# An attention and expert block on one core: gates folded into two matrices, a longer ScalarE share, and another order of the opening transfers

## The chip, the core and the metric

The kernel runs on one core of a Trainium2 chip. It drives five engines by hand: TensorE (PE) multiplies matrices, VectorE (DVE) and ScalarE (ACT) do elementwise work, GpSimd (POOL) does elementwise work and indexed transfers, and SyncE (SP) issues the other transfers. Each engine runs its own list of instructions in order, and semaphores tie the lists together. The metric is the device time of one execution in microseconds (us), the median over runs.

## What is computed

The input is x, 32 sequences of 256 tokens with 128 features. The reference, cut down:

```
mod = silu(c) @ wmod                      # per sequence: sa, ca, ga, sb, cb, gb
ga, gb = sign * max(|.|, 0.25)            # gates, one row of 128 per sequence
h = layernorm(x) * (1 + ca) + sa
q, k, v = h @ w_q.T, h @ w_k.T, h @ w_v.T # 32, 32 and 128 features
sq, sk = elu_plus_one(q), elu_plus_one(k)
local  = causal_linear_attention(sq, sk, v) / clip(denominator)
memout = (sq @ memory) / clip(sq @ memory_norm)
x = x + ga * ((g * memout + (1 - g) * local) @ w_o.T)
h = layernorm(x) * (1 + cb) + sb
x = x + gb * top2_of_8_experts(h)         # 128 -> 512 -> gelu -> 128
```

## The kernel before

**Stages.** The work is cut into 64 tiles of 128 tokens; a pair is two sequences, four tiles, and there are 16 pairs. After an opening (loads, modulation, first statistics, small matrices) come the steps of the pair stage, p = -1 to 17. In step p every engine works on up to three pairs: p, q = p - 1 and r = p - 2. Pair p is normalised, turned, projected to q, k and v and scored; pair q gets its attention products and its new x; pair r gets the second layer norm and its router logits. After steps 7, 13 and 17 a routing block, `route(g)`, chooses experts for the 6, 6 and 4 pairs so far. Then the expert loop walks 85 slots of 256 rows, and the gathered results are mixed into x and stored.

**Order.** Nothing is scheduled by a planner. Each engine has its own function `step(p, j)`, and the order of the lines in it is the order on that engine. `steps` calls it: steps -1 to 3 are written out, with extra work between them from a small table (`after`), steps 4 to 7 and 8 to 13 are hardware loops, and 14 to 17 are written out again.

**What a pair needs before the change.** `wvo` is w_v times w_o, and `memo` is the memory times w_o, both 128 wide and the same for all sequences; the gate g of the reference is already in them. PE makes V = h @ wvo (L957), the scores (L975, L976), the memory products from `memo` (L923), and the local products (L943 to L945). The first column of `memo` and of V gives the denominators. ACT scales the memory product into T1 (L510), DVE adds the scaled local product into T2 (L694), multiplies by the sequence's gate `GA` (L705) and adds x into X1 (L715); ACT copies X1 back into X (L551). DVE does both normalisations (`norm`, L647). The gate rows reach all 128 partitions through DRAM: `gate_pair` is stored to `gate_rows` (L312) and read back as a broadcast into GA (L314).

**Transfers.** All of SP's transfers go out in the order of its program: small inputs, x in eight parts, the expert weights W1 and W2 into WST, biases, the gate rows out and back, and then three stores that clear the slot rows in DRAM (`slot_rows<-zero`, L319). SP next waits for the first routing.

**Expert weights.** They are split into a high and a low half-precision part. DVE takes their maxima (`weight_bounds`, after step 1) and scales (`weight_scales`, after step 2); POOL scales, rounds and subtracts in eight pieces of 128x1024 (L424, L426, L428) during steps 3 to 6.

Of the kernel before, what the change touches and what calls it, by code (L numbers as in the profile page):

```python
# [6 lines left out]
def build_adaln_block(nc, A):  # L7
# [35 lines left out]
    LN1 = (0, 2 * PT, TILES)  # L43
# [4 lines left out]
    with ctx:  # L48
# [14 lines left out]
        mask = sb("mask", [128, 3 * TOK], f32)  # L63
# [15 lines left out]
        memo = sb("memo", [4 * DM, W], f32)  # L79
# [3 lines left out]
        rstd1 = sb("rstd1", [128, TILES], f32)  # L83
        ln1_scratch = sb("ln1_scratch", [128, 6 * TILES], f32)
# [11 lines left out]
        X1, T2, XN2, H2T = (attention(n) for n in (4, 5, 6, 7))  # L96
# [8 lines left out]
        T1 = sb("T1", [128, PT * D], f32)  # L105
# [66 lines left out]
        c_exp, g_exp, silu_ready, prep_mm = sem("c_exp"), sem("g_exp"), sem("silu_ready"), sem("prep_mm")  # L172
        mod_ready, gr_ready, w_ready = sem("mod_ready"), sem("gr_ready"), sem("w_ready")
        ln1_var, ln1_ln, ln1_exp = sem("ln1_var"), sem("ln1_ln"), sem("ln1_exp")
        bnd_ready, bnd_all, wb_ready, wb_all = sem("bnd_ready"), sem("bnd_all"), sem("wb_ready"), sem("wb_all")
        sw_ready, ws_step, ws_ready = sem("sw_ready"), sem("ws_step"), sem("ws_ready")
# [5 lines left out]
        am_ready = sem("am_ready")  # L182
        rc_link, rc_ready, t1_ready, t2_ready = sem("rc_link"), sem("rc_ready"), sem("t1_ready"), sem("t2_ready")
        x1_link, x_kept, stats_link = sem("x1_link"), sem("x_kept"), sem("stats_link")
        var_ready, ln2_ln, ln2_exp, newton_link = sem("var_ready"), sem("ln2_ln"), sem("ln2_exp"), sem("newton_link")
# [33 lines left out]
        def steps(eng, step, route, after={}):  # L219


            for p in range(-1, 4):
                step(p, p % 2)
                after.get(p, lambda: None)()

            for g, (first, last) in enumerate(((0, 2), (2, 5))):
                with eng.Fori(first, last) as n:
                    for k in range(2):
                        step(2 * n + 4 + k, k)
                route(g)  # L230
            for p in range(PAIRS - 2, PAIRS + 2):
                step(p, p % 2)
# [61 lines left out]
        def _(sp):  # L294
# [19 lines left out]
            sp.dma_start(GA[:].rearrange("p (b d) -> p b d", d=D),  # L314
                         gsc[:, 0:D].rearrange("(o b) d -> o b d", o=1).broadcast_to([128, BATCH, D])).then_inc(ga_in, 16)
# [35 lines left out]
            sp.wait_ge(ws_ready, E)  # L351
            ring(0)
            sp.wait_ge(x1_link, 2 * PAIRS - 1)
# [25 lines left out]
        def _(pool):  # L379
# [6 lines left out]
            for c in (0, 2):  # L386
                m = mask[:, c * TOK:(c + 1) * TOK]
# [679 lines left out]
```

## Time and profile before

| | us |
|---|---|
| median of 3 runs (lowest, highest) | 596.2 (594.98, 596.95) |
| the profiled execution, its own time | 596.73 |
| its span, first to last instruction | 594.8 |
| first pair's scores masked on DVE (start of step 1) | 34.23 |
| start of step 4 on DVE | 81.38 |
| end of the last routing block | 273.05 |
| busy PE / DVE / ACT / POOL | 396.8 / 486.0 / 292.2 / 342.6 |

The busy times are sums over stages with different limits. The pair stage ends where the last routing block ends, and the expert loop can't start before that.

### The profile page before, as it was taken

The page shows a single profiled execution, that of the slowest core. Times are in us where ns is not written, and L with a number is a line of the kernel's source. Part 1 is how long each engine was busy: PE and PEld are TensorE (multiplying, and loading weights), DVE is VectorE, ACT ScalarE, POOL GpSimd, SP SyncE. Part 2 cuts the span into 40 slices and gives each one's busy share as a digit, 9 for nine tenths or more (in the row PEclk, how much of TensorE's full clock was granted, in tenths as well). Part 3 has the DMA queues.
Part 4 walks back from the last instruction along what each step waited for, and adds up shares of the span by engine and source line. Part 5 has one row for each costly group of instructions (what it writes and reads, how often), then busy time and mean ns, then how long its engine had stood idle before and what let it go on. Part 6 is the DMA issues. An engine that isn't in the chain of part 4 may idle for free.

```text
span 594.8 us, 14339 instructions
## 1 busy us (share of the span) xinstructions
PE 396.8 (67%) x4176; PEld 345.7 (58%) x4177; DVE 486.0 (82%) x1075; ACT 292.2 (49%) x640; POOL 342.6 (58%) x324
## 2 busy tenths in 40 slices
PE   3543677772877828516999999999999999800000
PEld 3333556561766616414998898898888889700000
DVE  5969999988888888756888888988999999887324
ACT  1232635472677725534676676666666666500000
POOL 4000599900677716777777300687880787788672
PEclk9995655585788867656999999999999999955555
DMA  8989920000111121152655433555553455463232
GB/s 226 382 248 307 289 78 1 1 0 0 42 53 53 49 53 43 55 187 75 127 135 138 133 89 91 137 138 133 135 122 98 121 134 133 116 170 107 67 79 57
DMA packets 126012, 68.42 MB, mean 115 GB/s; under 512 B 53152, under 2 KB 121376, under 8 KB 125728
## 3 DMA queue, kind: packets, MB, share of 16 engines
q1 hardware_dynamic: 117792, 51.29, 31.4%
q0 software_dynamic: 8192, 16.79, 10.5%
q8 instruction: 13, 0.21, 0.2%
q14 instruction: 15, 0.12, 0.1%
HBM read 22.01 MB, written 34.90 MB: 96 GB/s over the span
## 4 chain that ended last, share of the span: by engine, by line
PE 34%; DVE 25%; POOL 16%; issue 12%; DMA 4%; ACT 3%; SPq 3%; DVEq 1%; ACTq 1%; POOLq 0%
POOL ROW L449 16%; PE psA L1028 14%; PE psA L1016 8%; DVE ATT L647 3%; PE psH L1016 3%; PE psV L1016 3%; DVE ATT L694 3%; DMA gate_rows<-gate_pair 2%; DVE ATT L715 2%; DVE AM L658 2%; PE psA L943 2%; DMA GA<-gate_rows 2%; ACT T L510 2%; SPq L304 2%; DVE stats L725 2%
## 5 line engine op out<-in xcount | busy, mean ns | idle before, releaser
L449 POOL DMA_INDIRECT ROW<-slot_out,POS x128 | 151.7, 1185 | 96.3 <-DMA slot_out<-VP 57.4
L438 POOL DMA_INDIRECT slot_rows<-ROW,POS x128 | 132.3, 1034 | 84.1 <-issue 70.8
L1028 PE MATMUL psA<-WST,ATT 128*128 x2040 | 134.6, 220 | 3.4 <-DVE VP L868 2.9
L1028 PEld LDWEIGHTS psA<-WST,ATT 128*128 128x128 f16 x2040 | 123.7, 98 | 10.6 <-issue 5.3
L859 DVE SCALAR_TENSOR_TENSOR ATT<-ATT,f_scales 128x1024 f16<-128x1024 f32 x85 | 109.2, 1284 | 3.0
L568 ACT ACTIVATE ATT<-psA,b1T,f_scales 128x256 f32<-128x256 f32 x172 | 83.1, 563 | 42.8 <-PE psA L1016 42.3
L857 DVE TENSOR_SCALAR ATT<-ATT,f_scales 128x1024 f16<-128x1024 f32 x85 | 64.8, 763 | 25.4 <-ACT ATT L568 25.3
L1016 PE MATMUL psA<-WT,WST 128*128 128x256 f16 x516 | 64.8, 276 | 10.0 <-DVE RT L784 3.6
L1016 PEld LDWEIGHTS psA<-WT,WST 128*128 x516 | 48.0, 99 | 19.0 <-issue 12.4
L568 ACT ACTIVATE ATT<-psV,b1T,f_scales 128x256 f32<-128x256 f32 x84 | 42.9, 561 | 32.7 <-PE psH L1016 32.7
L943 PE MATMUL psA<-VP,AM 128*128 128x129 f32 x64 | 21.4, 435 | 34.6 <-DVE AM L658 34.6
L568 ACT ACTIVATE ATT<-psH,b1T,f_scales 128x256 f32<-128x256 f32 x84 | 42.8, 567 | 0.0
L868 DVE SCALAR_TENSOR_TENSOR VP<-psA,f_scales,b2B 128x256 f32<-128x256 f32 x85 | 40.5, 478 | 1.9 <-PE psA L1028 1.9
L943 PEld LDWEIGHTS psA<-VP,AM 128*128 128x128 f32 x64 | 15.7, 302 | 43.7 <-issue 29.1
L878 DVE TENSOR_TENSOR ROW<-ROW,CW x16 | 19.6, 1222 | 25.4 <-POOL flag L456 25.3
L500 ACT ACTIVATE KT<-SIG 32x256 f32<-32x256 f32 x32 | 13.3, 414 | 45.8 <-DVE SIG L673 45.6
L1016 PE MATMUL psV<-WT,WST 128*128 128x256 f16 x252 | 35.0, 276 | 0.0
L1016 PE MATMUL psH<-WT,WST 128*128 128x256 f16 x252 | 35.0, 276 | 0.0
L424 POOL TENSOR_SCALAR WT<-WST,f_scales 128x1024 f32<-128x1024 f32 x8 | 23.6, 2948 | 12.3 <-DVE f_scales L848 11.6
L1016 PEld LDWEIGHTS psH<-WT,WST 128*128 x252 | 25.0, 99 | 3.2
L547 ACT ACTIVATE ROW<-psH 128x1024 f16 (+1 forms) x16 | 16.4, 1024 | 20.2 <-PE psH L993 20.2
L647 DVE TENSOR_SCALAR ATT<-X,mean,rstd 128x128 f32 (+1 forms) x64 | 24.5, 459 | 1.1 <-issue 0.6
(190 smaller groups left out, 743.0 us busy)
## 6 DMA issues: line engine op xcount, KB each, us to landing
slot_out<-VP SPq DMA_DIRECT2D x85, 128.0 KB
slot_rows<-zero SPq DMA_DIRECT2D x2, 3968.0 KB, 26.1
X<-in_x SPq DMA_DIRECT2D x8, 512.0 KB, 6.9
WST<-in_W SPq DMA_DIRECT2D x2, 2048.0 KB, 12.4
GA<-gate_rows SPq DMA_DIRECT2D x2, 2048.0 KB, 9.8
out<-X SPq DMA_DIRECT2D x16, 256.0 KB, 2.4
slot_rows<-zero SPq DMA_DIRECT2D x1, 2944.0 KB, 27.7
slot_rows<-ROW,POS POOLq DMA_INDIRECT x128, 2.2
```

The lines of the kernel that those rows point to most:

```text
L424: nc.gpsimd.tensor_scalar(WT[:], w, f_scales[:, n:n + 1], None, ALU.mult).then_inc(ws_step, 1)
L438: nc.gpsimd.indirect_dma_start(xg[g], bass.IndirectOffsetOnAxis(ap=POS[:, k * TILES + t:k * TILES + t + 1], axis=0), ROW[:, t * 2 * D:(t + ...
L449: nc.gpsimd.indirect_dma_start(YG[:, o:o + D], None, yg[g], bass.IndirectOffsetOnAxis(ap=POS[:, i:i + 1], axis=0)).then_inc(gathered[c % 2 ...
L568: last = nc.scalar.activation(G[:, k % 2, m * SLOT:(m + 1) * SLOT], psU[k % 2][m // 2][:, m % 2 * SLOT:(m % 2 + 1) * SLOT], ACT.Gelu, bias ...
L647: return nc.vector.tensor_scalar(out, x, mean, rstd, ALU.subtract, ALU.mult)
L857: nc.vector.tensor_scalar(GH[:, k % 2, :], G[:, k % 2, :], f_scales[:, 3:4], None, ALU.mult).then_inc(ghigh_ready, 1)
L859: nc.vector.scalar_tensor_tensor(out=GL[:, k % 2, :], in0=G[:, k % 2, :], scalar=f_scales[:, 3:4], in1=GH[:, k % 2, :], op0=ALU.mult, op1= ...
L868: nc.vector.scalar_tensor_tensor(out=halves(YR[:, k, :]), in0=halves(psD[k % 2][:, 0:SH * D]), scalar=f_scales[:, 4:5], in1=bias, op0=ALU. ...
L878: nc.vector.tensor_tensor(y, y, cw, ALU.mult).then_inc(mix_link, 1)
L943: mm(product(LOCAL, b, 0), am[:, 0:TOK], v[:, 0, :], start=True, stop=True)
L1016: last = mm(o, W1S[:, ds(e * 2 * FF + a * FF + m * 128, 128)], XT[:, k, b * SLOT:(b + 1) * SLOT], start=(c == 0), stop=(c == 2))
L1028: last = mm(psD[k % 2][:, h * D:(h + 1) * D], a[:, k % 2, i:i + TOK], W2S[:, ds(e * 2 * FF + b * FF + m * D, D)], start=(m == 0 and c == 0 ...
```

## The change

**Gates.** The gate row of a sequence is multiplied into its own copy of `wvo`, in place in GA, and into its own copy of `memo`, in a new array MEMO (32 of each 64 partitions, 16 pairs, 129 columns). The first two pairs are made on DVE from a PE broadcast; POOL makes the other 14 with three products each. PE reads V's matrix from GA. The memory matrices of a pair are copied by a transfer from MEMO into one of two buffers MR, and PE multiplies by MR.

**Recombination.** DVE makes T1 = memory product / denominator + x, and then X = local product / denominator + T1, in place. The multiplication by the gate, the addition of x, X1 and the copy back are gone.

**ScalarE.** It normalises for the first layer norm (four instructions a step, with a new array `shift1`), copies the unmasked middle block of the scores, and scales the expert weights in 16 pieces of 128x512 in steps 4 to 7. POOL keeps the rounding and the subtraction, in 16 pieces. The scale of the split is folded into the modulation.

**Opening.** The order of DVE's and SP's work changes, the first-norm statistics are made in three parts instead of two, and the weight maxima and scales come one step later.

```diff
-    LN1 = (0, 2 * PT, TILES)
+    LN1 = (0, 2 * PT, 6 * PT, TILES)
+    EARLY = 2
...
@@ block.sync @@
-            for n in range(1, 8):
+            sp.dma_start(Xv[:, 8:16, :], xt[:, 8:16, :]).then_inc(x_in[1], 16)
+            sp.wait_ge(gr_ready, 1)
+            sp.dma_start(gsc, gate_pair[:, 0:2 * D]).then_inc(gr_out, 16)
+            sp.wait_ge(gr_out, 16)
+            sp.dma_start(GA[:, 2 * EARLY * D:].rearrange("p (b d) -> p b d", d=D),
+                         gsc[2 * EARLY:, 0:D].rearrange("(o b) d -> o b d", o=1).broadcast_to([128, BATCH - 2 * EARLY, D])
+                         ).then_inc(ga_in, 16)
+            for n in range(2, 8):
...
-            sp.wait_ge(gr_ready, 1)
-            sp.dma_start(gsc, gate_pair[:, 0:2 * D]).then_inc(gr_out, 16)
-            sp.wait_ge(gr_out, 16)
...
             sp.wait_ge(zero_ready, 1)
             for g in range(GROUPS):
...
+            def memory(n, j):
+                p = 2 * n + j
+                ge(sp, mem_done, p - 1)
+                ge(sp, fold_ready, p - EARLY + 1)
+                sp.dma_start(MR[:, j, :], MEMO[:, ds(p, 1), :].rearrange("p o c -> p (o c)")).then_inc(mr_in[j], 16)
+            sp.wait_ge(w_ready, 1)
+            for j in range(2):
+                memory(0, j)
+            with sp.Fori(1, PAIRS // 2) as n:
+                for j in range(2):
+                    memory(n, j)
...
@@ block.gpsimd @@
+            for p in range(EARLY, PAIRS):
...
+                    nc.gpsimd.tensor_tensor(MEMO[h, p, 1:W], GA[h, (2 * p + b) * D:(2 * p + b + 1) * D], memo[h, :],
+                                            ALU.mult).then_inc(memo_ready, 1)
...
+                nc.gpsimd.tensor_tensor(pair, pair, wvo[:].rearrange("p (o d) -> p o d", o=1).broadcast_to([128, 2, D]),
+                                        ALU.mult).then_inc(fold_ready, 1)
...
@@ block.scalar, step @@
+                    for t in range(PT):
+                        last = nc.scalar.activation(XN[:, 1 - j, t * D:(t + 1) * D], X[:, ds((p + 1) * PT * D + t * D, D)],
+                                                    ACT.Identity, bias=shift1[:, ds((p + 1) * PT + t, 1)],
+                                                    scale=rstd1[:, ds((p + 1) * PT + t, 1)])
...
+                if weights:
+                    scale_weights(half - 2, 2 * j)
...
-                    nc.scalar.activation(X[:, ds(q * PT * D, PT * D)], X1[:], ACT.Copy).then_inc(x_kept, 1)
...
@@ block.vector, step @@
+                    ge(dve, mem_done, q + 1)
+                    inverse(MEMORY, 2 * q + 1)
+                    for c in range(PT):
+                        last = nc.vector.scalar_tensor_tensor(
+                            out=T1[:, c * D:(c + 1) * D], in0=product(MEMORY, c // 2, c % 2, 1),
+                            scalar=RC[:, 4 + c:5 + c], in1=X[:, ds(q * PT * D + c * D, D)], op0=ALU.mult, op1=ALU.add)
...
-                    nc.vector.tensor_tensor(tv, tv, gv, ALU.mult).then_inc(x1_link, 1)
...
-                    nc.vector.tensor_tensor(X1[:], X[:, ds(q * PT * D, PT * D)], T2[:], ALU.add).then_inc(x1_link, 1)
...
-            steps(dve, step, route, {-1: gates_and_scales, 0: other_statistics, 1: weight_bounds, 2: weight_scales})
+            steps(dve, step, route, {-1: scales, 0: other_statistics, 1: lambda: statistics(2), 2: last_statistics, 3: weight_scales})
...
@@ block.tensor, step @@
-                            mm(product(MEMORY, b, t), SIG[b * 64:b * 64 + DM, 1 - j, t * TOK:(t + 1) * TOK],
-                               memo[b * 64:b * 64 + DM, :], start=True, stop=True)
...
+                    ge(pe, mr_in[j], 16 * (half + 1))
+                    for b in range(2):
+                        for t in range(2):
+                            last = mm(product(MEMORY, b, t), SIG[b * 64:b * 64 + DM, j, t * TOK:(t + 1) * TOK],
+                                      MR[b * 64:b * 64 + DM, j, :], start=True, stop=True)
+                    last.then_inc(mem_done, 1)
```

Two places in the order of instructions matter to what follows. The first is SP, from the second part of x to the first transfer of the step stage. Before (X is x, WST the expert weights, b1T and b2B biases, GA the gates, WT the rows of the first expert slots):

```order
L304 DMA X<-in_x 128x8x128 x7
L306 DMA WST<-in_W 128x4096 x2
L308 DMA b1T<-in_b1T 128x32
L309 DMA b2B<-in_b 128x1024
L312 DMA gate_rows<-gate_pair 32x256
L314 DMA GA<-gate_rows 128x32x128
L319 DMA slot_rows<-zero 128x62x256 x2
L319 DMA slot_rows<-zero 128x46x256
L333 DMA_TRANSPOSE WT<-slot_rows 128x2x256 x4
```

And of the change, from the same place (MR<-MEMO are the memory matrices of pairs 0 and 1):

```order
L313 DMA gate_rows<-gate_pair 32x256
L315 DMA GA<-gate_rows 128x28x128
L320 DMA X<-in_x 128x8x128 x6
L322 DMA WST<-in_W 128x4096 x2
L324 DMA b1T<-in_b1T 128x32
L325 DMA b2B<-in_b 128x1024
L329 DMA slot_rows<-zero 128x62x256 x2
L329 DMA slot_rows<-zero 128x46x256
L366 DMA MR<-MEMO 128x129 x2
```

The gate rows have moved ahead of six parts of x and of the weights, and a transfer that PE reads in every step now stands behind the clearing stores.

The second place is PE, in step 2, the first step that has all three pairs. Before, from the last local product of pair 1 (VP is V, XN2 and H2T lie in ATT):

```order
L945 MATMUL psA<-VP,AM 128x129
L951 MATMUL psH<-ident,ATT 128x128 x4
L957 MATMUL psV<-wvo,ATT 128x128 x4
L966 MATMUL psX<-ident,ATT 128x128 x4
L975 MATMUL psA<-SIG,KT 128x256
L976 MATMUL psA<-SIG,KT 128x128
L975 MATMUL psA<-SIG,KT 128x256
L976 MATMUL psA<-SIG,KT 128x128
L986 MATMUL psQK<-wgh,HH 128x8
```

And of the change, from pair 1's memory products to the first router product:

```order
L1070 MATMUL psA<-MR,SIG 128x129 x4
L998 MATMUL psQK<-ATT,wqk 64x256 x2
L1007 MATMUL psH<-ident,ATT 128x128 x4
L1016 MATMUL psA<-VP,AM 128x129
L1017 MATMUL psA<-VP,AM 128x129
L1018 MATMUL psA<-VP,AM 128x129
L1016 MATMUL psA<-VP,AM 128x129
L1017 MATMUL psA<-VP,AM 128x129
L1018 MATMUL psA<-VP,AM 128x129
L1027 MATMUL psV<-GA,ATT 128x128 x4
L1038 MATMUL psQK<-wgh,HH 128x8
```

The transposes of the second norm (L951, now L1007) have moved ahead of the local products, and the router products ahead of the transposes of the next pair (L966, now L1055) and of the scores; in the program the memory products end a step instead of opening the next.

## Rows read from the trace of the kernel before

**Rows 1.** Stretches: us; busy PE, PEld, DVE, ACT, POOL; PE clock; DMA share, GB/s.

```profile
34.20:81.40 47.20, 27.20 (x180) 22.37 (x180) 40.59 (x104) 19.75 (x47) 15.12 (x8) 0.68 0.98 280
81.40:136.80 55.40, 40.32 (x260) 32.42 (x260) 50.94 (x133) 30.31 (x72) 35.28 (x18) 0.59 0.00 0
149.60:211.80 62.20, 48.34 (x398) 41.45 (x396) 54.01 (x199) 45.02 (x106) 46.59 (x48) 0.83 0.15 50
224.30:261.70 37.40, 21.63 (x187) 18.60 (x186) 26.87 (x101) 20.62 (x48) 28.50 (x29) 0.68 0.33 106
273.00:530.00 257.00, 237.45 (x3056) 216.38 (x3053) 225.49 (x282) 165.51 (x341) 160.32 (x145) 0.98 0.50 125
```

**Rows 2.** Timeline of SP: start and length of its issuing, us.

```profile
5.65 9.21 SPq L304 DMA_DIRECT2D X<-in_x  x7
...
18.11 0.43 SPq L312 DMA_DIRECT2D gate_rows<-gate_pair  x1
...
33.14 32.93 SPq L319 DMA_DIRECT2D slot_rows<-zero  x3
```

**Rows 3.** Transfers by kind: KB each, us from issue to landing.

```profile
slot_rows<-zero SPq DMA_DIRECT2D x2, 3968.0 KB, 26.1
X<-in_x SPq DMA_DIRECT2D x8, 512.0 KB, 6.9
WST<-in_W SPq DMA_DIRECT2D x2, 2048.0 KB, 12.4
...
slot_rows<-zero SPq DMA_DIRECT2D x1, 2944.0 KB, 27.7
...
b2B<-in_b SPq DMA_DIRECT2D x1, 512.0 KB, 14.9
...
gate_rows<-gate_pair SPq DMA_DIRECT2D x1, 32.0 KB, 14.6
...
wgT<-in_wgT SPq DMA_DIRECT2D x1, 4.0 KB, 2.3
```

**Rows 4.** The line of the clearing stores: issue times in ns, first and last start.

```profile
L319 SPq DMA_DIRECT2D slot_rows<-zero x3: 5157/13083/14606, 33.1 to 51.5; - x3
```

**Rows 5.** Timeline of DVE in the opening.

```profile
15.87 0.41 DVE L805 SCALAR_TENSOR_TENSOR gate_pair<-gate_pair 32x256 f32<-32x256 f32 x1
...
20.14 10.92 DVE L614 BATCH_NORM_STATS2 stats<-X 128x6 f32<-128x128 f32 x56
...
45.23 8.74 DVE L832 TENSOR_REDUCE w_bound<-WST 128x1 f32<-128x4096 f32 x2
```

**Rows 6.** Groups on DVE, 150 to 211 us (six steps): busy us, mean ns.

```profile
L647 DVE TENSOR_SCALAR ATT<-X,mean,rstd 128x128 f32 x24 | 6.8, 364 | 0.3
...
L715 DVE TENSOR_TENSOR ATT<-X,ATT 128x512 f32<-128x512 f32 x6 | 4.1, 682 | 0.0
```

**Rows 7.** Timeline of PE, one step.

```profile
191.88 0.80 PE L943 MATMUL psA<-VP,AM 128*128 128x129 f32 x2 [1.18 <-DVE AM L658]
...
195.22 1.06 PE L957 MATMUL psV<-wvo,ATT 128*128 128x128 f32 x8
196.50 0.66 PE L966 MATMUL psX<-ident,ATT 128*128 128x128 f32 x4 [0.22 <-DVE ATT L647]
...
199.26 0.18 PE L986 MATMUL psQK<-wgh,HH 128*128 128x8 f16 x1 [0.50 <-DVE HL L709]
...
199.96 0.22 PE L993 MATMUL psH<-identh,HL 128*128 128x128 f16 x1
```

**Rows 8.** Groups on ACT, 150 to 211 us.

```profile
L547 ACT ACTIVATE ROW<-psH 128x1024 f16 x6 | 6.1, 1024 | 4.5 <-PE psH L993 4.5
L541 ACT ACTIVATE ATT<-psX,modT 128x256 f32<-128x256 f32 x12 | 6.1, 559 | 0.0
...
L551 ACT ACTIVATE X<-ATT 128x512 f32 x5 | 3.1, 622 | 0.0
```

**Rows 9.** Groups on DVE, 66 to 118 us, while POOL splits weights.

```profile
L647 DVE TENSOR_SCALAR ATT<-X,mean,rstd 128x128 f32 (+1 forms) x12 | 10.0, 924 | 0.5 <-issue 0.4
```

More of the change, by code:

```diff
@@ L217, in links, with steps @@
             return link
-        def steps(eng, step, route, after={}):
+        def steps(eng, step, route, after={}, first_loop={}):
             for p in range(-1, 4):
-                step(p, p % 2)
+                step(p, p % 2, p // 2)
                 after.get(p, lambda: None)()
@@ L477, in _, with scale_weights @@
             nc.scalar.activation(gate_terms[:, 0:1], gate[:], ACT.Exp, scale=-1.0).then_inc(g_exp, 1)
+            def scale_weights(n, k):
+                c = 8 * n + 2 * k
+                for i in range(2):
+                    ge(act, ws_ready, c + i + 1)
+                    o = ds((c + i) * FF, FF)
+                    nc.scalar.activation(WT[:, i * FF:(i + 1) * FF], WST[:].rearrange("p n c -> p (n c)")[:, o], ACT.Copy,
+                                         scale=f_scales[:, ds(n, 1)]).then_inc(ws_scaled, 1)
             def first_norm(n):
@@ L486, in _, with step @@
             first_norm(0)
-            def step(p, j):
+            def step(p, j, half, weights=False):
                 q, r = p - 1, p - 2
+                if has(r):
+                    ge(act, var_ready, r + 1)
+                    nc.scalar.activation(rstd2[:, 1, :], rstd2[:, 0, :], ACT.Ln).then_inc(ln2_ln, 1)
+                    ge(act, ln2_ln, r + 1)
+                    nc.scalar.activation(rstd2[:, 2, :], rstd2[:, 1, :], ACT.Exp, scale=-0.5).then_inc(ln2_exp, 1)
                 if has(p):
@@ L544, in step @@
                     last.then_inc(hT_ready, 1)
+                if weights:
+                    scale_weights(half - 2, 2 * j + 1)
                 if has(r):
@@ L559, in route @@
                 nc.scalar.activation(RT[:, 1, :], RT[:, 0, :], ACT.Exp).then_inc(ez_ready, 1)
-            steps(act, step, route, {0: lambda: first_norm(1)})
+            steps(act, step, route, {0: lambda: first_norm(1), 1: lambda: first_norm(2), 3: lambda: act.wait_ge(ln1_ready, 3)},
+                  first_loop={"weights": True})
             def gelu(t, k, n, e):
@@ L690, in step @@
-                if has(q):
+                    inverse(LOCAL, 2 * q + 2)
                     ge(dve, t1_ready, q + 1)
@@ L907, in _ @@
             for n, k in enumerate((2, 5)):
-                mm(psQK[0:BATCH, n * D:(n + 1) * D], c_silu[:], wmod[:, k * D:(k + 1) * D], start=True, stop=True)
+                last = mm(psQK[0:BATCH, n * D:(n + 1) * D], c_silu[:], wmod[:, k * D:(k + 1) * D], start=True, stop=True)
+            last.then_inc(mod_mm, 1)
             pe.wait_ge(small_in, 16 * 7)
@@ L936, in step @@
                     last.then_inc(qk_done, 1)
+                if has(r):
+                    ge(pe, xn2_ready, r + 1)
+                    ge(pe, row_ready, r)
+                    if isinstance(r, int) and r == 0:
+                        pe.wait_ge(w_ready, 1)
+                    for t in range(PT):
+                        last = nc.tensor.transpose(psH[:, t * D:(t + 1) * D], XN2[:, t * D:(t + 1) * D], ident[:])
+                    last.then_inc(xn2_turned, 1)
                 if has(q):
                     ge(pe, vp_ready, q + 1)
+                    ge(pe, am_side, q + 1)
+                    ge(pe, am_ready, q + 1)
                     for b in range(2):
-                        ge(pe, am_ready, 2 * q + b + 1)
                         am, v = AM[:, b, :], VP[:, 1 - j, 2 * b:2 * b + 2, :]
```

324 lines of the change are left out of this document (166 added, 158 removed).

## The prediction

> **What bounds the kernel now.** I first cut the span into stretches at the places where DVE starts a step or ends a routing block [rows 1]. The expert loop, 273 to 530 us, keeps PE busy for 237 of 257 us; no line of it changes, and neither the loop nor the gathers behind it can start before the last routing block ends at 273.05. So what the pair stage gains or loses arrives at the end one for one. Inside the pair stage DVE is the fullest engine (54.0 of 62.2 us in steps 8 to 13), PE is next (48.3), ACT third (45.0). These six steps take 10.4 us each. Steps 4 to 7 take 13.9 each; there POOL splits the weights, and a DVE normalisation takes 924 ns [rows 9] where it later takes 364 [rows 6].
>
> Next I read SP's timeline, since the change gives PE something to wait for from there. The gate rows, 32 KB, are issued at 18.11 [rows 2] and land 14.6 us later, at 32.7, while 4 KB issued into a queue with little ahead of them need 2.3 [rows 3]. The reader is to see that a small transfer waits for all that was issued before it. The clearing stores then hold SP for 32.93 us, to 66.07 [rows 2], because issuing stalls while the queue is full; the last of them is issued from 51.5 on [rows 4] and lands 27.7 later [rows 3], at 79.2. Today nobody needs SP in that time: its next work is the first expert rows after a routing block.
>
> **The change, part by part. The memory matrices.** PE can't make pair 0's memory products in step 0 before MR is filled, and MR's transfer is issued behind the clearing stores. PE runs its list in order, so step 1's query and key product, local products and transposes stand behind that wait, and with them DVE and ACT. When does MR land?
>
> - The gate rows are ready at 16.3 us before [rows 5]. DVE's operations ahead of them are nearly the same in the new order, so I keep 16.3. Only the second part of x is in the queue, so they land after 2.3 [rows 3], at 18.6. From then on the queue is full to the end.
> - Broadcast and clearing stores: 2048 + 2 x 3968 + 2944 = 12928 KB (the broadcast is 32 rows of 512 bytes on 128 partitions) from 32.7 to 79.2 make 278 KB per us. Loads: seven parts of x, two of weights and b2, 7 x 512 + 2 x 2048 + 512 = 8192 KB, from 5.65 [rows 2] to 32.7 make 303 KB per us.
> - Now 28 rows and the stores are 12672 KB, 45.6 us; six parts of x and the rest 7680 KB, 25.3 us. 18.6 + 45.6 + 25.3 = 89.5. With MR's own landing and the four products, the release comes at 91.
>
> Step 1 began at 34.2 before and can go on only at 91: **+56.8 us**. The bounds of the release are 80 (MR needs only 2.3 after its issue, and issuing ends 79.2 - 66.07 = 13.1 before the last landing) and 95 (all at 278).
>
> The row of the gate rows fits a rule of the Trainium skill, DMA: Bandwidth & Descriptors, section Queues, rings and completion order: each DMA engine takes descriptors in the order of its ring, though a later transfer may finish its writes before an earlier one. By its first half the sum stays; its second half taken alone would allow the 80 and make it 639.
>
> **Steps 1 to 3**, 47.2 us before [rows 1]. Each should take 9.5, between PE's busy time of 8.1 a step and the 10.4 of the settled steps: 28.5. Behind the release now stands what DVE did before it: the statistics of 40 of 56 tiles, 10.92 x 40/56 = 7.8 [rows 5], and the short operations on them, which take 3.2 between 31.06 and 34.23. The weight maxima, 8.7 [rows 5], and some 13 short operations for the scales, 2.6 by estimate, stay inside. 28.5 + 7.8 + 3.2 + 8.7 + 2.6 = 50.8: **+3.6**. Three steps at 8.1 or 10.4 make it -0.6 or +6.3.
>
> **The arithmetic of a step.** DVE loses four normalisations, 1.1 us a step (6.8/6), the addition of x, 0.7, and the gate multiplication of the same 128x512 size [rows 6]; masking shrinks by a third. It gains T1, four operations of 128x128 taken at the 1.1 of the normalisations, and a second short reciprocal. So DVE's 9.0 a step falls to about 7.7. ACT loses T1 and the copy back (0.6 [rows 8]) and gains four normalisations and a copy, about even at 7.5. PE's products are the same. Were busy time the bound, a step would fall to PE's 8.1. But the new order closes a ring: logarithm, exponential and Newton steps (1.0 by estimate) let DVE normalise pair r (1.1); then PE goes through transposes, local products and V (191.88 to 196.28, 4.4 [rows 7]), router products and their transposes (0.9, 199.26 to 200.18) and pair p + 1's transposes (0.7); then ACT modulates (1.0) and copies the rows (1.0 [rows 8]) before it comes to the next logarithm. That is 10.1. Before, the transposes for p + 1 stood ahead of the router products, and the row copy ahead of nothing that PE needed at once. I take 10.1, nearest to the 10.4 that the same work takes now: steps 8 to 13 become 60.6 for 62.2, **-1.6**; the bounds are 48.6 and 62.2. Steps 14 to 17, two of them full, give **-0.5**. The routing blocks are untouched.
>
> **Steps 4 to 7**, 55.4 before. ACT puts four scalings of 128x512 into each, taken at the 622 ns of its copy of that size [rows 8], two of them between the modulation and the row copy: 10.1 + 2.5 = 12.6 a step, 50.4, **-5.0**. The lower bound is ACT's work alone, 4 x 10 = 40; the upper is today's 55.4, if rounding and subtraction on POOL still slow DVE.
>
> For that upper bound speaks a rule of the Trainium skill, SBUF — State Buffer, section SBUF: two separate sides: VectorE and GpSimd share a port pair that one instruction locks whole, and ScalarE has its own. The 924 against 364 ns agree. By it the scalings leave the contest but the second norm doesn't; with no gain in these steps the sum would be 655.
>
> **At nothing:** POOL's 42 folding products run between the landing of the gates, 18.6 + 1792/278 = 25, and the release at 91; each could take 1.5 us and be covered. Without the wait they would compete with DVE in steps 1 to 3. The next MR transfers are issued two steps ahead and need 2.3. The second broadcast into GA stays where it has a step to spare.
>
> **Sum:** 56.8 + 3.6 - 1.6 - 0.5 - 5.0 = +53.3 on the profiled execution's own 596.7, which is 0.5 above the median and inside the runs' spread: **650 us**, slower by 9%.
>
> **Rivals.**
> 1. MR lands soon after its issue although stores are still in flight: release at 80, **639 us**. For it: nothing but that no SBUF to SBUF transfer is in this trace. Against it: the gate rows' 14.6 us.
> 2. MR doesn't wait for the stores at all. This is the case on the other side. Then step 1 starts when x's third part (18.6 + 6.4 + 1.7 = 26.7), 8 tiles' statistics (1.6) and the short operations (3.2) are through, at 31.5, and the 650 becomes **590.5**. It decides as soon as MR lands before about 38. Against it: one program and one queue issue both, and issuing itself stalls on the stores.
> 3. The steps follow busy time instead of the ring: 48.6, 40 and some 4 us less in steps 14 to 17 make **623**. For it: DVE, the fullest engine, loses most. Against it: DVE's 9.0 of 10.4 shows that today's steps don't run at busy time either.
>
> **How the numbers follow.** I give 0.76 to the sum (its own range 636 to 661, from the release between 87 and 95 and the step bounds), 0.08 to rival 1, 0.07 to rival 2, 0.06 to rival 3 and 0.03 to something slower still. The range of 630 to 662 holds the sum and rival 1 and leaves out the rest. Within 0.3%, which is about what these runs can tell from no change, the time falls only by accident between rival 2 and the others: 0.02. Faster is rival 2 and a little more: 0.08. Slower: 0.90.
>
> **What would show it.** PE idle from about 25 to 90 us, ended by the MR transfer, with DVE waiting for the memory products; transfers without a break from about 19 to 90; the expert loop starting near 326 instead of 273 and lasting as long; steps 8 to 13 at 10.1, steps 4 to 7 at 12.6. I'm wrong if PE's first memory product comes well before the stores have landed; a pair stage much shorter than 235 us after the release would instead put the fault into the step terms.

## The result, and the profile after

The changed kernel takes 657.63 us (median of 8 runs, 656.33 to 659.21), the kernel before 596.57 beside it (594.98 to 597.66): a ratio of 1.103, 95% interval 1.101 to 1.105, slower by 61 us. The prediction said 650 (630 to 662).

The first view is SP's timeline, start and length of its issuing, in us. It answers [rows 2].

```profile
16.64 0.33 SPq L313 DMA_DIRECT2D gate_rows<-gate_pair  x1
...
18.54 15.51 SPq L320 DMA_DIRECT2D X<-in_x  x6
...
37.29 37.10 SPq L329 DMA_DIRECT2D slot_rows<-zero  x3
74.43 202.68 SPq L366 DMA_DIRECT2D MR<-MEMO  x16
```

The line of the clearing stores answers [rows 4]: issue times in ns, first and last start.

```profile
L329 SPq DMA_DIRECT2D slot_rows<-zero x3: 433/14212/22366, 37.3 to 60.2; - x3
```

The next is the transfers by kind (KB each, us from issue to landing), for [rows 3].

```profile
slot_rows<-zero SPq DMA_DIRECT2D x1, 2944.0 KB, 27.2
...
MR<-MEMO SPq DMA_DIRECT2D x16, 64.5 KB, 1.9
...
gate_rows<-gate_pair SPq DMA_DIRECT2D x1, 32.0 KB, 1.5
```

Then PE's timeline from the scores of pair 0 to the first memory products and the query and key product behind them. In brackets is the idle time ahead of a row, and what ended it.

```profile
26.75 0.64 PE L1065 MATMUL psA<-SIG,KT 32*128 32x128 f32 x4
87.62 1.24 PE L1070 MATMUL psA<-MR,SIG 32*128 32x129 f32 x8 [60.23 <-DMA MR<-MEMO]
88.78 1.12 PE L998 MATMUL psQK<-ATT,wqk 128*64 128x256 f32 x4
```

The third clearing store is issued at 60.2 and takes 27.2, so it lands at 87.4. The first MR transfer is issued at 74.43 and lands at 87.6, 13.1 later and 0.2 behind that store; PE starts at 87.62. Of the 16 transfers of MR half take 1.9 or less. Of this one's 13.1 us its own issue on SP lasts 10.38, where later ones are issued in 0.49. The reader is to see one idle stretch of 60 us with a single end: the landing of MR, which comes right behind the landing of a store that was issued long before and that PE doesn't need.

The same stretches as in [rows 1], with the columns of that group: the blocked opening, steps 1 to 3 from the release on, 4 to 7, 8 to 13, 14 to 17, and most of the expert loop.

```profile
26.00:88.90 62.90, 2.67 (x18) 1.99 (x20) 5.54 (x20) 1.58 (x5) 22.76 (x42) 1.00 1.03 311
88.90:137.20 48.30, 24.53 (x184) 21.35 (x184) 40.03 (x149) 22.11 (x54) 0.39 (x1) 0.75 0.02 6
137.20:198.50 61.30, 31.19 (x256) 28.29 (x258) 33.27 (x129) 37.45 (x80) 21.51 (x26) 0.69 0.01 4
215.70:276.60 60.90, 44.87 (x404) 39.85 (x404) 45.95 (x193) 45.18 (x104) 46.08 (x47) 0.81 0.17 55
289.20:323.80 34.60, 20.99 (x185) 19.04 (x186) 24.87 (x105) 17.82 (x38) 26.35 (x27) 0.70 0.35 112
335.30:592.00 256.70, 237.43 (x3055) 216.99 (x3053) 224.88 (x280) 165.53 (x341) 159.39 (x146) 0.98 0.50 125
```

The expert loop starts 62 us later and is as long as before. In steps 4 to 7 no engine is even two thirds busy: these are waits, not work. POOL's timeline there shows the largest one (L459 rounds a piece of weights, L461 subtracts):

```profile
126.11 0.39 POOL L453 PARTITION_ALL_REDUCE w_bound_all<-w_bound  x1 [71.53 <-DVE w_bound L892]
146.07 0.61 POOL L459 CAST WST<-WT 128x512 f16<-128x512 f32 x1 [19.58 <-ACT WT L516]
153.78 1.14 POOL L461 TENSOR_TENSOR WST<-WT,WST 128x512 f16<-128x512 f32 x1 [7.10 <-issue]
...
155.56 1.15 POOL L461 TENSOR_TENSOR WST<-WT,WST 128x512 f16<-128x512 f32 x1
```

The first subtraction of the stage starts 7.10 us after the rounding that feeds it, though nothing that the profile knows holds it ("issue"); later ones follow at once. ACT's third scaling needs a buffer that this subtraction frees, and waits 7.05. Then comes ACT's normal step, here step 6:

```profile
169.76 0.72 ACT L516 ACTIVATE WT<-WST,f_scales 128x512 f32 x1
171.83 0.72 ACT L516 ACTIVATE WT<-WST,f_scales 128x512 f32 x1 [1.35 <-POOL WST L461]
...
178.00 1.02 ACT L556 ACTIVATE ATT<-psH,modT 128x256 f32<-128x256 f32 x2 [3.15 <-PE psH L1007]
```

DVE starts a new step at 137.24, 146.78, 169.04, 183.60 and ends step 7 at 198.46: 9.5, 22.3, 14.6 and 14.9 us. `route(0)` then takes 17.2 where it took 12.8, because its exponential on ACT stands behind the last scalings: DVE waits 3.85 for it, where it waited 0.55. On DVE's timeline:

```profile
203.50 0.35 DVE L823 TENSOR_REDUCE RS<-RT 128x24 f32<-128x192 f32 x1 [3.85 <-ACT RT L609]
```

### The profile page after: what moved, and what is told of

It is laid out like the page before. It is cut to its first block, busy times and chain, and to the rows that moved or that the text cites. A ratio compares the mean times of both kernels' runs of the same rounds, so it can differ in the third digit from the quotient of the medians.

```text
span 657.5 us, 14576 instructions
## 1 busy us (share of the span) xinstructions
PE 380.9 (58%) x4184; PEld 340.7 (52%) x4185; DVE 454.5 (69%) x1076; ACT 306.4 (47%) x658; POOL 342.6 (52%) x374
## 4 chain that ended last, share of the span: by engine, by line
PE 33%; POOL 16%; DVE 16%; issue 12%; SPq 9%; ACT 8%; DMA 3%; ACTq 1%; DVEq 1%; POOLq 0%
POOL ROW L481 14%; PE psA L1105 13%; PE psA L1093 7%; SPq L329 6%; PE psH L1093 3%; PE psV L1093 3%; PE psH L1007 3%; DVE ATT L722 2%; SPq L320 2%; DMA MR<-MEMO 2%; ACT ROW L604 2%; DVE stats L665 1%; POOL WST L461 1%; DVE w_bound L891 1%; ACT ATT L556 1%
## 5 line engine op out<-in xcount | busy, mean ns | idle before, releaser
L470 POOL DMA_INDIRECT slot_rows<-ROW,POS x128 | 130.6, 1020 | 61.6 <-issue 50.0
L1007 PE MATMUL psH<-ident,ATT 128*128 128x128 f32 x64 | 17.4, 425 | 76.1 <-DVE ATT L722 76.1
L1007 PEld LDWEIGHTS psH<-ident,ATT 128*128 128x128 f32 x64 | 11.2, 212 | 83.5 <-DVE ATT L722 83.5
L1070 PE MATMUL psA<-MR,SIG 32*128 32x129 f32 x128 | 11.9, 293 | 60.2 <-DMA MR<-MEMO 60.2
L731 DVE TENSOR_SCALAR DN<-psA 128x4 f32<-128x4 f32 x32 | 4.9, 155 | 55.4 <-PE psA L1070 52.0
L541 ACT ACTIVATE RL<-psQK 128x256 f32<-128x256 f32 x16 | 6.0, 375 | 77.3 <-PE psQK L998 77.3
L1070 PEld LDWEIGHTS psA<-MR,SIG 32*128 32x128 f32 x128 | 10.4, 194 | 60.5 <-DMA MR<-MEMO 60.5
L556 ACT ACTIVATE ATT<-psH,modT 128x256 f32<-128x256 f32 x32 | 16.3, 560 | 39.7 <-PE psH L1007 39.7
L1093 PE MATMUL psV<-WT,WST 128*128 128x256 f16 x252 | 34.7, 274 | 0.0
## 6 DMA issues: line engine op xcount, KB each, us to landing
slot_rows<-zero SPq DMA_DIRECT2D x1, 2944.0 KB, 27.2
```

Source lines behind the costliest of these rows:

```text
L470: nc.gpsimd.indirect_dma_start(xg[g], bass.IndirectOffsetOnAxis(ap=POS[:, k * TILES + t:k * TILES + t + 1], axis=0), ROW[:, t * 2 * D:(t + ...
L556: last = nc.scalar.activation(H2T[:, b * SEQ:(b + 1) * SEQ], psH[:, b * SEQ:(b + 1) * SEQ], ACT.Identity, bias=modT[:, ds(3 * BATCH + 2 * ...
L1007: last = nc.tensor.transpose(psH[:, t * D:(t + 1) * D], XN2[:, t * D:(t + 1) * D], ident[:])
L1070: last = mm(product(MEMORY, b, t), SIG[b * 64:b * 64 + DM, j, t * TOK:(t + 1) * TOK], MR[b * 64:b * 64 + DM, j, :], start=True, stop=True)
L1093: last = mm(o, W1S[:, ds(e * 2 * FF + a * FF + m * 128, 128)], XT[:, k, b * SLOT:(b + 1) * SLOT], start=(c == 0), stop=(c == 2))
```

## The experiments

The first theory was that of the prediction: one transfer behind the clearing stores costs the 55 us, a ring through ACT and PE sets the steps. Its rival for the opening was that transfers in flight, whatever their queue, keep MR waiting. For steps 4 to 7 the trace of after gave a new question, POOL's 7 us.

**e1_mr_act_queue.** SP's loop of MR transfers is gone; ACT issues the transfer for pair p + 1 in step p, from its own queue. The clearing stores stay on SP.

```diff
...
-            for j in range(2):
-                memory(0, j)
...
+                if isinstance(p, int) and p == 0:
+                    act.wait_ge(w_ready, 1)
+                    act.dma_start(MR[:, 0, :], MEMO[:, 0, :]).then_inc(mr_in[0], 16)
+                if has(p) and has(p + 1):
+                    ge(act, mem_done, p)
+                    ge(act, fold_ready, p + 2 - EARLY)
+                    act.dma_start(MR[:, 1 - j, :], MEMO[:, ds(p + 1, 1), :].rearrange("p o c -> p (o c)")
+                                  ).then_inc(mr_in[1 - j], 16)
```

> The changed kernel with one thing undone: the memory matrices are copied by ScalarE's own DMA queue (pair p+1's copy issued in step p, pair 0's in step 0), so that no clearing store stands ahead of them; everything else as in the change. Theory A (the wait for the clearing stores on SyncE's queue is the loss): the first memory product starts at 29 to 32 us instead of 87.6, the pair stage keeps its 246 us behind that, so the whole takes about 600 us (594 to 606), a loss of 57 us made good. Rival B (the wait is for something else that ends late, the folding on GpSimd or the broadcast): the first product stays after 54 us, where the folding ended, and the time stays above 622. Rival C (ScalarE's queue shares the rings' order with SyncE's): product at 87 again, 655 to 660.

Measured: 605.04 us, ratio 1.0145 (1.0127 to 1.0164). PE's timeline shows the first memory product:

```profile
30.02 1.24 PE L1064 MATMUL psA<-MR,SIG 32*128 32x129 f32 x8 [2.61 <-DMA MR<-MEMO]
```

It starts at 30.02 where it started at 87.62, while parts of x are still in flight and the weights and stores follow. So 52.6 of the 61 us are the place in SP's queue, and not the traffic. The traffic itself costs some 4 us by estimate: MR is issued on ACT at 23.62 and has PE start 6.4 later, where a transfer of this size takes 1.9. The folding on POOL lost its cover with this and cost next to nothing: it now runs from 28.11 to 54.21, beside DVE's work from the memory products to the mask of step 2. That work takes 17.4 us (36.13 to 53.54), and 17.7 in the changed kernel (88.91 to 106.61), where POOL had finished folding. That this kernel is still 8 us behind the one before comes from steps 4 to 7 (61.5 us) and `route(0)` (17.2).

**e2_double_clear.** The clearing stores are made a second time, into spare rows in DRAM, ahead of the MR transfers.

```diff
...
+            for g in range(GROUPS):
+                sp.dma_start(spare[g].rearrange("(t p) d -> p t d", p=128),
+                             zero[:].rearrange("p (o d) -> p o d", o=1).broadcast_to([128, ST[g] * SH, 2 * D])).then_inc(zeroed, 16)
...
```

> The changed kernel with the clearing stores made twice (a second set into spare rows of the same size, ahead of the memory transfers); nothing else differs. Theory A: 10880 KB more stand ahead of the first memory matrix; at 280 to 290 KB per us that is 37.5 to 39 us, so the first product starts near 126 and the time is about 695 (692 to 699). Rival (only the issuing of the stores holds the transfer back, or PE waits for something else): a shift well below 35 us or none, 658 to 680.

Measured: 698.51 us (one run). PE's first memory product:

```profile
126.55 1.24 PE L1074 MATMUL psA<-MR,SIG 32*128 32x129 f32 x8 [100.05 <-DMA MR<-MEMO]
```

PE starts 38.9 later for 10880 KB more, 279 KB per us: the release moves with the bytes ahead of it, as the sum assumed. Whether MR waits for its turn in the queue or SP waits to hand it in, e1 and e2 don't tell apart; either way the stores stand ahead of it.

**e3_logs_first.** The logarithm and exponential of the second norm go to the end of the step before, ahead of ACT's row copy.

```diff
-                if has(r):
-                    ge(act, var_ready, r + 1)
-                    nc.scalar.activation(rstd2[:, 1, :], rstd2[:, 0, :], ACT.Ln).then_inc(ln2_ln, 1)
...
+                if has(q):
+                    ge(act, var_ready, q + 1)
+                    nc.scalar.activation(rstd2[:, 1, :], rstd2[:, 0, :], ACT.Ln).then_inc(ln2_ln, 1)
...
                 if has(r):
                     ge(act, parts_turned, r + 1)
```

> The changed kernel with one thing moved: ScalarE takes the logarithm and exponential of a pair's second norm at the end of the step that made its statistics, ahead of the row copy, instead of behind it at the head of the next step. Ring theory (the step is set by logarithm, Newton, second norm, transposes, local products, V, router, transposes of the next pair, modulation, row copy): the row copy's 1.0 us leaves the ring, steps 8 to 13 fall from 60.9 to 55 to 57 us and the whole by 8 to 12, to 646 to 650. Rival (VectorE's or PE's own work sets the step): steps 8 to 13 stay within 0.5 us of 60.9, and the time stays at 657.

Measured: 651.91 us, ratio 1.0936 (1.0918 to 1.0954), 5.7 less. Steps 8 to 13 take 57.0 instead of 60.9. No work went away, so a chain through the row copy did set these steps. It gave 0.65 us a step of the copy's 1.0.

**e4_pool_weights.** POOL scales the weights again, in the new 16 pieces; ACT's scalings are gone.

```diff
...
+                nc.gpsimd.tensor_scalar(wt, w, f_scales[:, n:n + 1], None, ALU.mult).then_inc(ws_scaled, 1)
                 pool.wait_ge(ws_scaled, c + 1)
...
-                  first_loop={"weights": True})
+                  first_loop={})
```

> The changed kernel with the weight scaling given back to GpSimd (16 pieces of 128x512: scale, round, subtract, all on GpSimd, as soon as the scales are there), so that ScalarE scales nothing. If ScalarE's scalings and their waits for GpSimd are what makes steps 4 to 7 take 61 us: these steps fall to about 54 to 57 (VectorE slowed by GpSimd as before the change, some 13.9 a step) and the whole is 650 to 654. If it is GpSimd's contention with VectorE that makes them long: GpSimd now works 50 us without a break and the steps grow to 62 or more, 658 to 665.

Measured: 644.09 us, ratio 1.0789 (1.0766 to 1.0811), 13.5 less, better than both expectations. POOL's timeline, and steps 4 to 7:

```profile
124.76 0.39 POOL L453 PARTITION_ALL_REDUCE w_bound_all<-w_bound  x1 [70.75 <-DVE w_bound L897]
135.60 1.58 POOL L461 TENSOR_SCALAR WT<-WST,f_scales 128x512 f32<-128x512 f32 x1 [10.46 <-DVE f_scales L912]
137.25 0.61 POOL L463 CAST WST<-WT 128x512 f16<-128x512 f32 x1
137.95 1.15 POOL L465 TENSOR_TENSOR WST<-WT,WST 128x512 f16<-128x512 f32 x1
```

```profile
135.70:184.90 49.20, 32.91 (x268) 29.93 (x268) 38.50 (x129) 29.80 (x69) 45.86 (x41) 0.76 0.02 5
```

No operation on POOL comes late here: the scaling waits for its scales, the rest follows at once. The steps take 12.3 each instead of 15.3, and `route(0)` takes 15.1 instead of 17.2. DVE's operations do get slower with POOL at work (38.5 us busy for 33.3, and a normalisation of 128x128 takes 684 ns instead of 340), yet the step gets shorter, since DVE waits less.

**e5_early_subtract, e6_subtract_before, e7_early_product.** What are the 7 us? An all-reduce on POOL takes the maximum of a value over all partitions. The program has two: one of bounds at 17 us, ahead of the folding, and one of the weight maxima at 126 us, which is a single instruction in the traces (the expectations speak of two). One tiny subtraction is put behind the all-reduce of the weight maxima, or ahead of it, or a product in its place behind it.

```diff
             pool.wait_ge(wb_ready, 1)
             nc.gpsimd.partition_all_reduce(w_bound_all[:, 0:3], w_bound[:, 0:3], 128, bass.bass_isa.ReduceOp.max).then_inc(wb_all, 1)
+            nc.gpsimd.tensor_tensor(gate_terms[:, 6:7], ones[:, 0:1], ones[:, 1:2], ALU.subtract)
```

> The changed kernel, with one subtraction of 128x1 put on POOL right behind the two all-reduces of the weight maxima, so that POOL's first subtraction of this stage no longer stands between ScalarE's scaling and the second half of a weight. Theory A: the 7.1 us that POOL spent ahead of its first subtraction in step 5 is a one-time preparation that any first subtraction behind the all-reduce pays. Then the 7 us move to the early subtraction, where POOL only waits, the gap at the first weight piece falls below 1 us, step 5 goes from 22.3 us to about 15, steps 4 to 7 from 61.2 to about 54, and the total from 657.6 to about 650.5. Theory B: the gap belongs to the first piece itself (its operands, its rounding, or the wait on ScalarE). Then it stays at about 7 us and the total at 657 to 658. Theory C: the preparation is paid early but step 5 stays long because ScalarE waits for POOL in turn anyway: total 655 to 657 and no gap on POOL.

> The changed kernel with the same small subtraction on POOL, but ahead of the two all-reduces instead of behind them. If the 7 us belong to the first subtraction of the program (POOL has only multiplied until then), they are paid early, the gap at the first weight piece goes and the total is 651. If they belong to what comes after an all-reduce, the early subtraction changes nothing: gap of about 7 us at the first weight piece, total 657.

> The changed kernel with a small product of two columns on POOL right behind the all-reduces, where the earlier experiment had a subtraction. If the 7 us are paid by the first elementwise instruction of two tensors after an all-reduce, whatever its operation, the product pays them, the gap at the first weight piece goes, and the total is 651. If each operation pays for itself, the gap stays and the total is 657.

Measured: 651.09 us behind (ratio 1.0913, 1.0888 to 1.0938), 658.22 ahead, 651.84 with the product (one run each for the last two). POOL's timeline with the subtraction behind the all-reduce:

```profile
125.26 0.39 POOL L453 PARTITION_ALL_REDUCE w_bound_all<-w_bound  x1 [71.13 <-DVE w_bound L893]
133.38 0.18 POOL L454 TENSOR_TENSOR gate_terms<-ones 128x1 f32<-128x1 f32 x1 [7.73 <-issue]
145.08 0.61 POOL L460 CAST WST<-WT 128x512 f16<-128x512 f32 x1 [11.52 <-ACT WT L517]
145.78 1.16 POOL L462 TENSOR_TENSOR WST<-WT,WST 128x512 f16<-128x512 f32 x1
```

And ahead of it:

```profile
55.75 0.19 POOL L452 TENSOR_TENSOR gate_terms<-ones 128x1 f32<-128x1 f32 x1
127.04 0.39 POOL L454 PARTITION_ALL_REDUCE w_bound_all<-w_bound  x1 [71.10 <-DVE w_bound L893]
146.65 0.61 POOL L460 CAST WST<-WT 128x512 f16<-128x512 f32 x1 [19.22 <-ACT WT L517]
154.73 1.14 POOL L462 TENSOR_TENSOR WST<-WT,WST 128x512 f16<-128x512 f32 x1 [7.46 <-issue]
```

And the product behind it:

```profile
133.13 0.18 POOL L454 TENSOR_TENSOR gate_terms<-ones 128x1 f32<-128x1 f32 x1 [7.03 <-issue]
```

With the tiny instruction behind the all-reduce, subtraction or product, the gap moves to it and is gone from the weights; one ahead of the all-reduce pays nothing and helps nothing, and neither do the 42 products of the folding. So the gap belongs to the first operation on two tensors behind this all-reduce, whichever of the two it is. Theory A of the first expectation holds: 6.5 us on the path.

**e8_four_buffers.** As the early subtraction, with four buffers for scaled pieces.

```diff
-        WT = sb("WT", [128, 2 * FF], f32)
+        WT = sb("WT", [128, 4 * FF], f32)
...
-                wt = WT[:, c % 2 * FF:(c % 2 + 1) * FF]
+                wt = WT[:, c % 4 * FF:(c % 4 + 1) * FF]
...
-                                               op0=ALU.mult, op1=ALU.mult).then_inc(ws_ready, 2)
+                                               op0=ALU.mult, op1=ALU.mult).then_inc(ws_ready, 4)
```

> The changed kernel with the early small subtraction (651.1 alone) and four instead of two buffers for the scaled pieces, so that ScalarE's third and fourth scaling of a step no longer wait for POOL's subtractions of the first two. That wait was 1.1 to 1.35 us a step, in steps 4 to 7. If it is all on the path: 14.6 a step become 13.3, total 646. If ScalarE's own 2.7 us of scalings and the ring set the step anyway and the wait only fills slack: 650 to 651.

Measured: 647.24 us, ratio 1.0842 (1.0818 to 1.0866), 3.9 less than with two. ACT's timeline shows the third and fourth scaling of a step without a wait, as one row:

```profile
176.29 1.33 ACT L517 ACTIVATE WT<-WST,f_scales 128x512 f32 x2
```

The total agrees with the first reading (646), its place only in part: the full steps fall from about 14.7 to 14.3 (1.4 us in all), `route(0)` by 1.0, and the rest lies in later steps, for which I have no cause.

**c3_fix_pool, c4_fix_act, c5_fix_act_last.** Combinations: c3 is e1, e3 and e4; c4 is e1, e3 and the early subtraction of e5; c5 is c4 with ACT's four scalings behind the row copy.

```diff
                     last.then_inc(kt_ready, 1)
...
-                if weights:
-                    scale_weights(half - 2, 2 * j)
...
                     last.then_inc(hT_ready, 1)
-                if weights:
-                    scale_weights(half - 2, 2 * j + 1)
...
                                          ACT.Copy).then_inc(row_ready, 1)
+                if weights:
+                    scale_weights(half - 2, 2 * j)
+                if weights:
+                    scale_weights(half - 2, 2 * j + 1)
```

> Three edits tried apart are put together: memory matrices copied by ScalarE's own queue (605.0 alone), logarithm and exponential of the second norm ahead of the row copy (5.7 less alone), scaling of the expert weights back on POOL in 16 pieces (13.5 less alone). If the three add up: 605.0 - 5.7 - 13.5 = 586, faster than the kernel before by 1.8%. If the release from the clearing stores and the weights share a cause (folding on POOL now runs beside steps 1 to 3, and weight work follows it at once), the sum keeps only part: 590 to 596. Steps 8 to 13 should take 56 to 58, steps 4 to 7 47 to 50.

> Memory matrices by ScalarE's queue, logarithm and exponential ahead of the row copy, the early small subtraction on POOL, and the scaling of the weights left on ScalarE as in the change. If POOL's preparation is the gap: 605.0 - 5.7 - 7 = 592, faster than before by 0.7%; steps 4 to 7 then take 54 and not 61. If the gap stays with the first weight piece: 599. Against the combination with the scaling on POOL (586 expected) this tells whether ScalarE's part in the weights costs more than the one gap: by the sum of the single runs it still costs about 6.

> As the one before it, with both scaling pairs of a step behind the row copy instead of one between modulation and row copy. If what the scalings cost is the time that they stand between the second norm's logarithm and the row copy that waits on them, steps 4 to 7 fall from 54 to about 50 and the total to 588. If ScalarE's sum is the bound of these steps, or its waits for POOL are, the place doesn't matter: 591 to 593.

Measured, with ratios to before: c3 586.04 us, 0.9818 (0.9798 to 0.9837); c4 593.63, 0.9940 (0.9923 to 0.9957); c5 596.40, 0.9993 (0.9980 to 1.0007). The three parts of c3 add up (585.8 from the experiments that tried them apart), so each gives here what it gave alone, and c3 is faster than both kernels. Its stretches for steps 4 to 7 and 8 to 13:

```profile
83.80:129.30 45.50, 31.24 (x268) 28.38 (x268) 37.50 (x129) 29.93 (x69) 42.41 (x38) 0.77 0.09 26
146.00:203.30 57.30, 44.18 (x399) 39.19 (x401) 45.67 (x192) 44.88 (x104) 43.23 (x44) 0.82 0.17 57
```

c4 spends 52.6 in steps 4 to 7 against these 45.5, which is nearly all of its 7.6. c5 missed both of its numbers: the steps stay at 52.9, and with all four scalings of step 7 between the row copy and the routing's exponential, DVE waits 6.12 us for it instead of 4.12.

**c6_fix_dve_norm.** c3 with the first norm's application on DVE again.

```diff
-                    for t in range(PT):
-                        last = nc.scalar.activation(XN[:, 1 - j, t * D:(t + 1) * D], X[:, ds((p + 1) * PT * D + t * D, D)],
-                                                    ACT.Identity, bias=shift1[:, ds((p + 1) * PT + t, 1)],
-                                                    scale=rstd1[:, ds((p + 1) * PT + t, 1)])
...
+                    for t in range(PT):
+                        last = nc.vector.tensor_scalar(XN[:, 1 - j, t * D:(t + 1) * D], X[:, ds((p + 1) * PT * D + t * D, D)],
+                                                       rstd1[:, ds((p + 1) * PT + t, 1)], shift1[:, ds((p + 1) * PT + t, 1)],
+                                                       ALU.mult, ALU.add)
```

> The best combination so far (586.0) with the first layer norm's application given back to VectorE: four instructions of 128x128 a step between the subtraction for the router's low half and the local recombination. VectorE gets 1.1 us a step more (1.6 to 3.7 in steps 4 to 7, while POOL works), ScalarE 1.6 less. If VectorE's sum bounds: 17 steps by about 1 us and four by 2 more make 600 to 608. If the ring through logarithm, transposes and row copy sets the step, VectorE's new work stands between the recombination and the statistics on it, so part shows: 590 to 597. If ScalarE was the bound it gets faster: below 584.

Measured: 598.91 us, ratio 1.0038 (1.0024 to 1.0052), 12.9 more than c3, a little under the first case and above the second. Steps 4 to 7 and 8 to 13:

```profile
86.10:138.90 52.80, 34.93 (x268) 31.02 (x268) 44.93 (x145) 23.86 (x52) 49.20 (x44) 0.71 0.04 11
153.30:216.10 62.80, 45.39 (x404) 39.78 (x404) 51.57 (x216) 36.57 (x80) 47.53 (x48) 0.82 0.17 56
```

DVE has 7.4 and 5.9 us more of work there, and the stretches are 7.3 and 5.5 longer. So nearly all of this work, at the place where it stands, lies on the chain that sets the step, though DVE itself is idle for 11 of 62.8 us.

## Why the prediction was right, and where it was off

**The release**, the term that decided: 91 predicted, 88.9 measured (end of the first memory products), with a queue that ran slightly faster than the 278 and 303 KB per us. The gate rows were issued at 16.64 and landed after 1.5, at 18.1 for the 18.6 of the sum. That MR lands with the stores and not earlier answers rival 1: 13.1 us after its issue, and 0.2 behind the third store. That rival's 80 also took MR's issue to be short; it lasts 10.38. (The upper bound of 95 for the release comes to 93.3 when its terms are added up; the measured release lies below both.) e2 shows that the stores' bytes set it. Rival 2 was wrong for SP's queue; for another queue it is what e1 shows, with the product at 30.02. The first half of the rule of the Trainium skill, DMA: Bandwidth & Descriptors, section Queues, rings and completion order (descriptors are taken in ring order), agrees with this. Its second half (a later transfer may finish first) shows by 0.2 us in the opening, where `wqk`, issued at 2.21, lands at 6.3 and the first part of x, issued at 1.74, at 6.55; MR gained nothing by it.

**Steps 1 to 3:** 50.8 predicted, 48.3 measured from the release to the start of step 4. The sum was 2.5 too long, and which of its terms was, no run tells.

**Steps 4 to 7, the term that was mis-sized:** 50.4 predicted, 61.2 measured, outside the bounds of 40 to 55.4, and 4.4 more in `route(0)`, which the prediction called untouched. "10.1 + 2.5 = 12.6 a step" priced the four scalings rightly (0.66 to 0.72 us each) but left out what ACT would wait for. These stages came out 15.2 us longer than the sum had them (78.4 for 63.2). The one-time gap on POOL is 7.0 of it: in e5 the steps take 54.2 and `route(0)` still 17.2. The two buffers shared with POOL are 2.4: e8 takes 1.4 from the steps and 1.0 from `route(0)`. The other 5.8 are not taken apart; part of it is a Newton operation on DVE that takes 1.00 instead of 0.16 in three of these steps while POOL works. The rule weighed there, of the Trainium skill, SBUF — State Buffer, section SBUF: two separate sides, would have given no gain in this stage (655). In its part on DVE's operations the traces agree (340 ns with ACT's scalings, 684 with POOL's), but the time of the step went the other way: e4, with more work on POOL, is the faster one.

**Steps 8 to 13:** 60.6 predicted, 60.9 measured, the ring's 10.1 a step. The size was right and the path only in part. The prediction had the logarithm newly standing behind the row copy. It stood there before too, but with slack: in one of those steps its exponential ended at 191.49, and DVE came to the Newton operation that needs it only at 192.20. In the changed kernel DVE waits for it. ACT's timeline through one of these steps (its groups of before are in [rows 8]):

```profile
240.18 1.02 ACT L556 ACTIVATE ATT<-psH,modT 128x256 f32<-128x256 f32 x2 [2.32 <-PE psH L1007]
241.24 0.63 ACT L562 ACTIVATE HH<-ATT 128x512 f16<-128x512 f32 x1
241.77 1.63 ACT L569 ACTIVATE ATT<-X,shift,rstd 128x128 f32 x4
243.43 0.84 ACT L577 ACTIVATE KT<-SIG 32x256 f32<-32x256 f32 x2
244.29 0.60 ACT L587 ACTIVATE VP<-psV 128x512 f32<-128x512 f32 x1
244.92 1.02 ACT L596 ACTIVATE ATT<-psX,modT 128x256 f32<-128x256 f32 x2
245.83 1.02 ACT L604 ACTIVATE ROW<-psH 128x1024 f16 x1
246.74 0.21 ACT L534 ACTIVATE rstd<-rstd 128x4 f32<-128x4 f32 x1
246.98 0.20 ACT L536 ACTIVATE rstd<-rstd 128x4 f32<-128x4 f32 x1
...
250.33 1.02 ACT L556 ACTIVATE ATT<-psH,modT 128x256 f32<-128x256 f32 x2 [2.16 <-PE psH L1007]
```

And what comes on DVE and PE between its exponential (246.98) and its next modulation (250.33):

```profile
247.21 0.16 DVE L655 SCALAR_TENSOR_TENSOR rstd<-rstd 128x4 f32<-128x4 f32 x1 [0.65 <-ACT rstd L536]
...
248.97 1.11 PE L1007 MATMUL psH<-ident,ATT 128*128 128x128 f32 x4 [2.20 <-DVE ATT L722]
```

The prediction went from the second norm's transposes through PE's products to ACT. Here ACT works from 240.18 to 247.18 without a break. Its exponential releases the norm on DVE, this the transposes on PE, and these ACT's next modulation, for which ACT waits 2.16 behind three more short instructions. So in this step the closed chain is 7.0 us of ACT's list and some 3 through DVE and PE, 10.15 in all; PE's path of about the same length stands beside it. That e3 got back 0.65 and not 1.0 fits a second path close behind, but was not shown. On this chain a scaling in ACT's list can lengthen a step by its duration and its wait: steps 5 to 7 of the changed kernel take 4.6 more than these, with 2.8 of scalings and 1.1 to 1.35 of waits. Not all of it did: e8 took these waits away, and a step fell by under 0.5.

**Steps 14 to 17** took 34.7 for 37.4, a gain of 2.7 where 0.5 was predicted. **Folding** at nothing held, with cover and almost without it (22.8 us on POOL between 28.65 and 54.57; in e1 it ran beside step 1). **The expert loop** kept its length.

**Sum:** from the start of step 1 before, 34.2, to the release +54.7; steps 1 to 3 +1.2, 4 to 7 +5.8, `route(0)` +4.4, 8 to 13 -1.3, 14 to 17 -2.7, the rest +0.1: the last routing ends at 335.3 instead of 273.05, +62.2. Predicted was +53.3. That the total lies in the range is partly luck: steps 4 to 7 and `route(0)` were 15.2 too short in the sum, and the release, steps 1 to 3 and steps 14 to 17 too long by 2.1, 2.5 and 2.2. Without these errors the other way the time would have been some 664, above the range. Rival 3, steps at busy time, had no support.

**What the change is worth without the wait.** With only MR's queue changed (e1) it is still 1.4% slower than before. It takes the early exponential, which is new, and POOL's scaling, which undoes a part of the change, to make it 1.8% faster (c3). c6 shows that in this combination 12.9 us hang on the first norm standing on ACT; with the norm on DVE it is 0.4% slower than before.

## What to carry to other kernels

Ask of every transfer that a step waits for what else its issuing queue has been given before it: 64 KB behind some 20 MB, more than half of it stores that nobody needed yet, held PE for 60 us, and for 2.6 on another engine's queue. Where an engine's list is a closed chain with another's, moving work onto it can cost its duration and each wait that comes with it, even if the engine has idle time; so look for what the moved instruction shares a buffer with. When an experiment reverses a part, compare the step's length and not the busy time: POOL's slower scaling made DVE's operations longer and the step shorter.

## What was not expected of the hardware

POOL's first operation on two tensors behind the all-reduce of the weight maxima came some 7 us late in every run that has no scaling ahead of it: 7.10 in the changed kernel, 7.73 with the early subtraction, 7.03 with the product, 7.46 with the subtraction ahead, 6.67 to 7.61 in the other six. A rounding of 0.61 us between the two doesn't take the delay on itself; the subtraction behind it is late all the same. Not every all-reduce shows it. In the changed kernel the first product behind the earlier one, of the bounds, starts 0.14 us after the gates that it waits for have landed. In e4 a scaling is the first operation behind the later one and waits 10.46 us for its input; nothing behind it is late. Whether the delay lies hidden in these two waits no run tells. The Trainium skill, GPSIMD Engine Reference, section 2.1 Instruction dispatch, has the first call to a freshly loaded kernel pay about 6 us with no visible instruction. The size is near, and the profile shows no instruction on POOL in the gap; that it is a load was not shown here.
